# Gating stage of a fused attention and feed-forward kernel: odd blocks' low parts on VectorE, router products grouped by block, gate parts of VectorE taken one block at a time

**Profiler page.** How to read it: one execution, slowest core, us unless ns; L and a number is a source line. 1 busy time by engine, 2 the same in 40 slices (tenths; PEclk the granted TensorE clock), 3 DMA queues, 4 the chain that set the end, 5 groups by cost and what they waited for, 6 DMA issues and landing times. The chain is left out here.

```text
span 2218.4 us, 32712 instructions
## 1 busy us (share of the span) xinstructions
PE 2034.4 (92%) x11696; PEld 1162.3 (52%) x11696; DVE 1691.9 (76%) x4498; ACT 730.6 (33%) x1472; POOL 684.3 (31%) x630
## 2 busy tenths in 40 slices
PE   6999999999999999999999999989888999996187
PEld 3555555555555555555555555545444555553023
DVE  7887797887978878978878878779477564566774
ACT  5222203224224233242242242233253332444670
POOL 4200203224224333342242242212343220234590
PEclk8999999999999999999999999999999999998588
DMA  6554434234224333352252332155243333332002
GB/s 269 190 196 157 151 91 151 74 70 133 72 65 132 77 89 105 78 147 69 64 143 72 69 101 74 51 205 203 89 145 106 118 117 152 114 114 77 0 2 118
DMA packets 143562, 246.94 MB, mean 111 GB/s; under 512 B 69619, under 2 KB 94451, under 8 KB 136947
## 3 DMA queue, kind: packets, MB, share of 16 engines
q1 hardware_dynamic: 138804, 236.82, 33.6%
q0 software_dynamic: 4608, 8.20, 1.5%
HBM read 208.67 MB, written 26.21 MB: 106 GB/s over the span
## 5 line engine op out<-in xcount | busy, mean ns | idle before, releaser
L1819 DVE TENSOR_SCALAR_CACHE_REDUCE over<-t,best 128x622 f16<-128x622 f32 x640 | 522.1, 854 | 0.9
L1309 PE MATMUL acc<-c,wkv 128*128 128x411 f16 x2304 | 426.8, 338 | 6.5 <-DMA c<-latent_split 3.5
L721 POOL TENSOR_TENSOR p<-p,p 128x400 f16<-128x400 f32 (+1 forms) x224 | 215.0, 960 | 679.6 <-ACT p L980 679.2
L1322 PE MATMUL acc<-wkv,c 128*128 128x384 f16 (+1 forms) x1920 | 345.4, 332 | 0.0
L978 ACT ACTIVATE p<-stp 128x400 f32<-128x400 f32 (+1 forms) x224 | 112.8, 503 | 653.8 <-PE stp L1383 651.0
L1309 PEld LDWEIGHTS acc<-c,wkv 128*128 128x128 f16 x2304 | 222.1, 98 | 184.0 <-issue 11.8
L1543 PE MATMUL acc<-y_tok,w_c 128*128 128x400 f16 x1536 | 269.3, 335 | 3.8 <-DVE w_c L1756 3.7
L1322 PEld LDWEIGHTS acc<-wkv,c 128*128 128x128 f16 (+1 forms) x1920 | 189.1, 101 | 131.2 <-issue 14.4
L1543 PEld LDWEIGHTS acc<-y_tok,w_c 128*128 128x128 f16 x1536 | 150.3, 98 | 116.9 <-DVE w_c L1756 5.0
L1914 DVE TENSOR_REDUCE head_max<-sco 100x1 f32<-100x822 f32 x128 | 129.4, 1011 | 72.1 <-PE sco L1363 71.6
L1248 PE MATMUL acc<-y,w 128*128 128x400 f16 x960 | 165.8, 336 | 7.6 <-DVE w L1756 6.8
(11 more groups left out here) (276 smaller groups left out, 2899.5 us busy)
## 6 DMA issues: line engine op xcount, KB each, us to landing
t<-ctx SPq DMA_DIRECT2D x64, 722.0 KB, 4.3
c<-ctx SPq DMA_DIRECT2D x128, 361.0 KB, 3.8
w_c<-w SPq DMA_DIRECT2D x32, 1024.0 KB, 4.8
w_a<-wo SPq DMA_DIRECT2D x32, 768.0 KB, 4.4
w<-wq SPq DMA_DIRECT2D x12, 1024.0 KB, 6.8
x<-x SPq DMA_DIRECT2D x4, 1600.0 KB, 11.7
latent_split<-y SPq DMA_DIRECT2D x2, 3200.0 KB, 15.4
out<-x SPq DMA_DIRECT2D x16, 400.0 KB, 2.4
```

The costliest lines, as they stand in the source:

```text
L721: nc.gpsimd.tensor_tensor(p16[0:w, k % 4, 1, :], p32[0:w, k % 2, :], p16[0:w, k % 4, 0, :], ALU.subtract).then_inc(plo_done, 1)
L1309: mm = nc.tensor.matmul(acc[:, K_BANK[m] + h, 0:SH], wkv[:, l, j, m * P:(m + 1) * P], c16[:, r, j, half(h, SH)], start=(j == 0 and l == 0 ...
L1322: mm = nc.tensor.matmul(acc[0:w, V_BANK[n], 0:KD], c16[:, l, j, keys], wkv[:, r, j, KD:2 * KD], start=(j == 0 and (l, r) == (0, 0)), stop= ...
L1819: nc.vector.tensor_scalar(over[:, side, :], t32[:, 2 * (q % TR) + side, NQ:NC], lst[:, side, probe:probe + 1], None, ALU.is_gt, ALU.add, a ...
```

**Timings so far.**

- time, median of 3 runs: 2216.15 us (2211.84 to 2216.66)
- profiled execution: its time, its span: 2220.29 us, 2218.4 us
- busy over the span: TensorE, VectorE, ScalarE, GpSimd: 92%, 76%, 33%, 31%
- busy in the 20 us from 2120 to 2140: TensorE, VectorE, ScalarE, GpSimd: 17.98, 13.34, 16.00, 20.00 us
- busy in the 20 us from 2140 to 2160: 14.73, 15.89, 14.01, 20.00 us
- granted TensorE clock from 2100, 2120, 2140, 2160 (20 us each): 0.63, 0.91, 0.90, 0.84
- gate stage: first gate product, last mixture product: from 2096.15, to 2175.33 us

**Reference program.**

```python
# _L1_xattn_ref(layernorm(x)): mask = top 60 of the 100 tokens of each feature
A_S1 = _norm_active(_conv1d(crucial_x, conv_w), bn_gamma, bn_beta)      # one number per batch and feature
A_S2 = _norm_active(_conv1d(subcrucial_x, conv_w), bn_gamma, bn_beta)
return crucial_features * A_S1 + subcrucial_features * A_S2
# x = x + gate;   then _L1_ffn_ref(layernorm(x)):
router_logits = jnp.einsum('bsd,hd->bsh', x, Wr) + br                   # 8 experts
scores = H * jax.nn.softmax(router_logits, axis=-1)
low = jnp.einsum('bsd,hrd->bshr', x, A)                                 # 8 x 16 = 128 rows
out = jnp.einsum('bshr,hor,bsh->bso', low, B, scores)
return SCALING * out
```

**Change tried.** Three things move. GpSimd makes the low parts of even blocks only, and VectorE those of odd blocks (`gated_low_odd`, one pair behind, on a semaphore of its own). VectorE's two gate operations for a block stand together, the second block's behind the first block's addition, and GpSimd waits for the block's own two. TensorE takes the six mixture products of a block first and then its six router products, where it took them in turn. Beside that, one memset (`acc_s`) goes and the other one of that helper moves behind the scaling of the maps.

```diff
-            pool.wait_ge(zeroed, 7)
+            pool.wait_ge(zeroed, 6)
             def gate_features(m, par):
                 pool.wait_ge(sel_ready, m + 1)
-                pool.wait_ge(part_gate, 2 * m - par + 3)
+                pool.wait_ge(part_gate, 2 * m + 2)
...
                 for par in range(2):
                     gate_features(2 * i + par, par)
-                for par in range(2):
-                    gated_low(2 * i - 2 + par)
-            for par in range(2):
-                gated_low(J - 2 + par)
+                gated_low(2 * i - 2)
+            gated_low(J - 2)
...
             for j in range(J):
-                pe.wait_ge(ylo_ready, 3 * J + j + 1)
-                for l in range(2):
-                    for r in range(2 - l):
-                        for h in range(2):
-                            last = j == J - 1 and l == 1
-                            low = nc.tensor.matmul(acc[:, h, 0:NH_TOK], mixa[:, l, j, :], y_tok[:, h, j, r, :],
-                                                   start=(j == 0 and l == 0 and r == 0), stop=last)
-                            mm = nc.tensor.matmul(acc[0:EH + 1, 2 + h, 0:NH_TOK], wr16[:, l, j, :], y_tok[:, h, j, r, :],
-                                                  start=(j == 0 and l == 0 and r == 0), stop=last)
+                if j % 2:
+                    pe.wait_ge(c_lo[1], NB * J // 2 + j // 2 + 1)
+                else:
+                    pe.wait_ge(ylo_ready, 3 * J + j // 2 + 1)
+                for router in range(2):
+                    for l in range(2):
+                        wb = wr16[:, l, j, :] if router else mixa[:, l, j, :]
+                        for r in range(2 - l):
+                            for h in range(2):
+                                out = acc[0:EH + 1, 2 + h, 0:NH_TOK] if router else acc[:, h, 0:NH_TOK]
+                                mm = nc.tensor.matmul(out, wb, y_tok[:, h, j, r, :],
+                                                      start=(j == 0 and l == 0 and r == 0), stop=(j == J - 1 and l == 1))
...
             def zero(u, acc_s):
-                if u:
-                    nc.vector.memset(acc_s[:, :], 0.0).then_inc(zeroed, 1)
                 nc.vector.memset(square_sum(u), 0.0).then_inc(zeroed, 1)
...
             feature_max(2 * J - 1)
-            zero(1, acc_s)
             dve.wait_ge(cf_max, 2 * J)
...
                 nc.vector.tensor_scalar(t, t, 1.0 / n, None, ALU.mult).then_inc(band_step, 1)
+            zero(1, acc_s)
...
-            def part_gates(i):
+            def part_gates(m, par):
                 rest = slice(SHARE * NQ, NT)
+                own = yt[:, par, rest].rearrange("p (b t) -> p b t", t=NQ)
+                src = blk(mask, m)[:, rest].rearrange("p (b t) -> p b t", t=NQ)
+                dve.wait_ge(gated, m + 1)
                 for kind, op in enumerate((ALU.mult, ALU.add)):
...
+            def gated_low_odd(m):
+                dve.wait_ge(yhi_ready, 3 * J + m + 1)
+                nc.vector.tensor_tensor(part_tok(y_tok, m, 1), two(blk(x, m)), part_tok(y_tok, m, 0),
+                                        ALU.subtract).then_inc(c_lo[1], 1)
+
+            for m in range(4):
+                part_gates(m, m % 2)
+                if m > 1:
+                    add_gated(m - 2, m - 2)
             with dve.Fori(2, J // 2) as i:
-                part_gates(i)
-                for par in range(2):
-                    add_gated(2 * i - 2 + par, par)
-                    add_squares(1, 2 * i - 4 + par, par, acc_q, sq)
-            for par in range(2):
-                add_gated(J - 2 + par, par)
-                add_squares(1, J - 4 + par, par, acc_q, sq)
-            for par in range(2):
-                add_squares(1, J - 2 + par, par, acc_q, sq)
+                part_gates(2 * i, 0)
+                gated_low_odd(2 * i - 3)
+                add_gated(2 * i - 2, 0)
+                part_gates(2 * i + 1, 1)
+                add_squares(1, 2 * i - 4, 0, acc_q, sq)
+                add_gated(2 * i - 1, 1)
+                add_squares(1, 2 * i - 3, 1, acc_q, sq)
+            gated_low_odd(J - 3)
+            add_gated(J - 2, 0)
+            add_squares(1, J - 4, 0, acc_q, sq)
+            add_gated(J - 1, 1)
+            add_squares(1, J - 3, 1, acc_q, sq)
+            add_squares(1, J - 2, 0, acc_q, sq)
+            gated_low_odd(J - 1)
+            add_squares(1, J - 1, 1, acc_q, sq)
```

**After the run.** New time over old: 0.9975, so close to no change.

The changed kernel takes 2211.47 us (median of 12 runs, 2207.74 to 2216.15) against 2216.43 us of the kernel before in the same sessions: ratio 0.9975, 95% interval 0.9965 to 0.9984, that is 3.5 to 7.8 us faster. 13 us were predicted, and the time lies above the range. The profiled execution took 2210.95 us, its span 2209.2 us. Of the 9.2 us between the two spans, 2.6 arose ahead of anything that the change touches.

What follows compares the result with a forecast made beforehand. GpSimd was taken to bound the gating loop. 5 us from the loop, 7 from the tail and 1.4 from the memsets were summed to 13 us off 2216.15, so 2203 us, range 2197 to 2209.

Steps and rivals of the forecast that it cites:

- GpSimd bounds the gating loop at 8.5 us a pair: Gating loop: two gate products of 2.19 us and two low parts of 2.08 fill GpSimd without gap; other engines wait.
- A low part moved to VectorE makes the pair 7.7 us and six pairs give 5 us: Gating loop: GpSimd falls to 6.5 us a pair, VectorE becomes the limit at 7.7; six periods give 5 us.
- The odd low part holding up VectorE's order: Slower case in VectorE's order: odd low part waits for ScalarE's copy, period 11 us, six lose 15, 2222 us; chance 0.03.
- The end of the stage gives 7 us: After the last gate product: about 10 us remain where 18 were needed, TensorE nearly level with low parts; counted as 7.
- A memset goes and one moves, 1.4 us: Ahead of the convolution: one memset goes and the other moves behind the scaling, some 1.4 us off.

**Why the prediction was wrong.**

The main cause of the 5 us that were measured is TensorE's order. With the six mixture products of a block ahead of its six router products, a product takes 0.19 us instead of 0.27 at a granted clock of 1.00, and TensorE ends 3.6 us behind the last low part instead of 9.7. In the traces the kernel before with this grouping alone gained 4.8 us in the stage (some 0.7 of them by a shorter stretch at the 1.2 GHz clock, an estimate), the change without the grouping 2.2, the whole change 5.7. This ranking rests on one trace of each kernel: by the times the grouping alone gains 0.9 to 6.9 us and the change without it 0.9 to 7.1.

- **GpSimd bounds the gating loop at 8.5 us a pair.** Right as a reading of who waited for whom, wrong as a measure of GpSimd's work, and this is the step that failed first. The 2.19 and 2.08 us of its operations held time in which it was shut out by VectorE's additions: with no addition beside them two gate products of the kernel before take 3.71 us together, and a low part of the changed kernel takes 1.70. By these its own work was about 7.1 us of the 8.5. Lines of the kernel before, where an addition ends at 2119.90, 0.84 us behind GpSimd's low parts at 2119.06:

```profile
2096.15 3.71 POOL L837 TENSOR_TENSOR xc_g<-yf,yt_g 128x800 f32<-128x800 f32 x2 [18.31 <-ACT yt_g L1172]
...
2114.94 4.12 POOL L842 TENSOR_TENSOR y_tok<-x,y_tok  x2
...
2118.32 1.58 DVE L2369 TENSOR_TENSOR x<-x,xc_g 128x800 f32 x1
```

- **A low part moved to VectorE makes the pair 7.7 us and six pairs give 5 us.** Wrong: the pair stayed at 8.54 us. VectorE's operations with two SBUF operands (the additions, the new low part) and GpSimd's operations take turns, so moving a low part between these two engines moves it inside one queue. The low part was sized at 1.4 us from the additions beside GpSimd, as if GpSimd went on meanwhile; it takes 0.99 us with GpSimd idle and 1.70 where it has to wait for GpSimd's low part. With one operand of it read from PSUM, as many elements, the pair fell to 7.85 us (one run; the odd low parts are other numbers by it), and with that and a later place in VectorE's order to 7.63.
- **The odd low part holding up VectorE's order.** The prediction named this as its way to slower and priced it at a pair of 11 us. The wait happened, at 1.04 us a pair for ScalarE's copy; such a pair did not. It wasn't the limit by itself: with the low parts placed behind the square sums the wait was gone, the two engines shut each other out for longer instead (VectorE's low part 2.15 us, addition 1.49, GpSimd's low part 2.45), and the pair was 8.39 us. With the operand in PSUM the same move took the pair from 7.85 to 7.63 us.
- **The end of the stage gives 7 us.** The mechanism was right and the size was off: 4.9 us, of which the changed kernel keeps 1.4 with the products in turn again. From the last gate product to the last mixture product it took 12.5 us (2153.66 to 2166.11) where 10 were summed. The sum left out that the odd low part of the pair before stands ahead of the last additions, waits 1.79 us for its copy and takes 1.94 beside GpSimd; it ends 2.5 us behind the last gate product (2156.17). The price of a product at the end, 0.33 us, was the duration of one record; the spacing is 0.19, so the last block's twelve took 2.2 us instead of 4.
- **A memset goes and one moves, 1.4 us.** Right ahead of the convolution, too much by the end of it. The scaling of the maps follows the last maximum 1.55 us sooner (1.64 to 0.09 us), as forecast. 0.8 us of it arrive at the first gate product, because the convolution behind it took 5.17 us instead of 4.48; in the kernel before with nothing but the products grouped, so with both memsets in place, it took 5.49, so this difference isn't laid to the change.

Together the change gives nothing from the loop's pairs instead of 5, 0.8 from its first pairs, 4.9 at the end, 0.8 ahead of the stage. That is 6.5 us by the two traces and 3.5 to 7.8 us by the times, with 13 forecast.

The Trainium skill, page "SBUF — State Buffer", section "Who interferes with whom", states that a VectorE instruction with two SBUF inputs contends with a GpSimd instruction that reads SBUF, that the port pair which they share is an exclusive lock, and that the order of issue decides which of them blocks. The traces agree: where the changed kernel's low part or an addition begins while GpSimd runs, it ends 0.84 to 0.85 us behind GpSimd's operation, and the low part with a PSUM operand runs inside GpSimd's gate product in 0.98 us.

Open is why a product costs 0.27 us in turn. The runs show that it goes with the change between 128 and 9 columns of weights at each product. In turn each product also has other weights than the one before, where the grouped order keeps the same ones for two or four products in a row; no run parts the two, and none shows what in TensorE takes the time.

**What to carry to other kernels.**

Before an elementwise operation is moved between GpSimd and VectorE, look in the timeline whether their operations end in step (here 0.85 us apart). If they do, the durations of both hold waiting, and a price taken from them is too high; here the move left the pair of blocks at 8.5 us. Where one operand can be read from PSUM, the two engines can run side by side (8.54 to 7.85 us a pair here). Group TensorE's products by their weights, and price a product by the spacing of starts, not by the length of a record.

**What the hardware showed beyond what was expected.**

- At a granted clock of 1.00 (2.4 GHz), 400-column products stand 0.27 us apart when 128-column and 9-column weights come in turn (kernel before, 2166.63 to 2175.26), and 0.19 apart in groups of six (1.12 us from group to group, changed kernel, 2161.65 to 2166.11). At a granted clock of 0.50 (1.2 GHz) the products in turn stand 0.44 us apart (kernel before, 2159.96 to 2166.07, behind 2.70 us without a product); a group of six then takes 2.1 (2159.80 to 2161.89 in the kernel before with the products grouped).
- A profile's duration of a GpSimd or VectorE operation includes the time in which the other one shuts it out: the addition of a block to x, always 128x800, shows 0.98 and 1.17 us in the changed kernel, 1.49 with the low parts behind the square sums, and 1.92 with their operand in PSUM beside that, by where GpSimd stands.
